# The weighted sum over nine taps: the last four tiles of each tap are added by VectorE behind the next product, and GpSimd has no part in it

## The chip, the cores and the metric

The kernel runs on one core of one Trainium2 chip. Its time is the device time of one execution in microseconds; of several executions the median is given. A profile comes from one further execution, whose own time is given beside its span. TensorE does the matrix products, VectorE (DVE), ScalarE (ACT) and GpSimd (POOL) the elementwise work, and SyncE issues most transfers.

## The reference, cut to what matters

A vision transformer of two layers on 64 images of 36 tokens (2304 tokens of 192 features). The change lies in the first layer's attention, a convolution whose nine weights per token and head are computed from the token itself. Each token's output is the weighted sum of the values of its nine neighbours; it is then added to the residual and normalised.

```python
def _sdconv(query, dw_w, pw_w, pw_b, ak_w, ak_b, pt_w, pt_b):   # H, K = 12 heads, 9 taps; 16 features a head
    ...
    kern = jnp.einsum('blhi,hki->blhk', ca, ak_w) + ak_b.reshape(H, K)
    w = jax.nn.softmax(kern, axis=-1)
    v = query @ pt_w.T + pt_b
    vp = jnp.pad(v, ((0, 0), (PAD, PAD), (0, 0)))
    idx = jnp.arange(l)[:, None] + jnp.arange(K)[None, :]
    win = vp[:, idx]
    winh = win.reshape(b, l, K, H, IPG)
    out = jnp.einsum('blkhd,blhk->blhd', winh, w).reshape(b, l, d)
    return out
...
h = _L0_tok_ref(x, ...)                                # patches to tokens
h = _layernorm(h + _L0_attn_ref(h, ...), axis=-1)      # the stage of the change
h = _layernorm(h + _L0_ffn_ref(h, ...), axis=-1)       # 8 experts, top 2, and a shared one
h = _layernorm(h + _L1_attn_ref(h, ...), axis=-1)      # attention over the 64 images
h = _layernorm(h + _L1_ffn_ref(h, ...), axis=-1)       # 8 experts, top 2
```

## The kernel before, in words

The tokens lie in `h` as 128 partitions by NT = 18 tiles of D = 192 float32 numbers. The kernel is a row of blocks, one for each part of the network: `patch_embedding`, `dynamic_convolution`, `experts` (which first runs `normalise` on the sum), `attention`, `experts`, `normalise`. In a block each engine has an instruction stream written out by hand. The streams are ordered among each other by semaphores alone, and all engines meet at the end of a block before any starts the next.

The change is in `dynamic_convolution`, from line 749 on. By then `v` holds the values with four tiles of neighbours on either side (22 tiles), and `kern` the softmaxed weights. For each of the K = 9 taps:

- VectorE multiplies 18 tiles of `v`, shifted by the tap, with the tap's weights into one of two buffers `prod[k % 2]` (L754, one instruction of 128x3456 elements). Call it product k.
- TensorE adds the first TS = 14 tiles of `prod` up over the taps in PSUM: a matmul with the identity for each pair of tiles, seven float32 matmuls in the source and 14 in the trace, into `banks` (L800). Call it tap k on TensorE.
- GpSimd adds the other four tiles onto `h` in place (L680, one instruction of 128x768 elements). Call it add k.

Because there are two buffers, product k waits until buffer k % 2 has been read by both readers: `prod_used >= k - 1` (add k-2 is done) and `prod_summed >= k - 1` (tap k-2 on TensorE is done):

```python
if k >= 2:
    dve.wait_ge(prod_used, k - 1)
    dve.wait_ge(prod_summed, k - 1)
```

After the ninth tap VectorE waits for TensorE and adds `banks` onto the first 14 tiles of `h` (L759). With that the block ends. The next block's first work is again on VectorE: the statistics of `h` (L499), then normalisation. Its first transfers (router, constants and expert weights, L869 to L873) are issued by SyncE after the block's end. SyncE's own stream in `dynamic_convolution` ends with the wait for the clearing of `slots` (L807, issued at the block's start).

Of the kernel before, what the change touches and what calls it, by code (L numbers as in the profile page):

```python
# [22 lines left out]
ALU = mybir.AluOpType  # L23
# [18 lines left out]
H, K, IPG = 12, 9, 16  # L42
# [562 lines left out]
def dynamic_convolution(nc, dr, h, xh, xl, ident, ones16, slots, fill):  # L605
# [4 lines left out]
    with ctx:  # L610
# [11 lines left out]
        prod = [sb(f"prod{u}", [P, NT, D]) for u in range(2)]  # L622
        banks = pst("banks", [P, 7, 512])
        pw, pk, pv = ([banks[:, b] for b in bs] for bs in ((0, 1), (2, 3, 4), (5, 6)))
        TS = 7 * NT // 9
# [4 lines left out]
        k_done, k_out, v_done, v_out, centred, exp_done, halo, prod_done, prod_used = (  # L630
            sem(n) for n in ("k_done", "k_out", "v_done", "v_out", "centred", "exp_done", "halo", "prod_done", "prod_used"))
# [5 lines left out]
        @block.sync  # L637
        def _(sp):
            sp.dma_start(wst[:], dr["dc_w"]).then_inc(w_in, 16)
            sp.dma_start(wdw[:], dr["dc_dw"]).then_inc(bias_in, 16)  # L640
            sp.dma_start(wpb[:], dr["dc_pwb"]).then_inc(bias_in, 16)
            sp.dma_start(akb[:], rows(dr["dc_akb"], P)).then_inc(bias_in, 16)
            sp.dma_start(ptb[:], rows(dr["dc_ptb"], 1)).then_inc(bias_in, 16)
            clear_slots(sp, slots, fill, filled)

            sp.wait_ge(v_out, NT + AHEAD)
            sp.wait_ge(edges, 1)
            with nc.allow_non_contiguous_dma(reason="rows of other partitions"):
                sp.dma_start(v[1:P:2, 0:PAD, :], v[0:P:2, NT:NT + PAD, :]).then_inc(halo, 16)
                sp.dma_start(v[0:P:2, NT + PAD:NTP, :], v[1:P:2, PAD:2 * PAD, :]).then_inc(halo, 16)  # L650
            sp.wait_ge(filled, 16 * RING)

        @block.gpsimd
        def _(pool):
            ch = Chain(pool, plink)
            nc.gpsimd.memset(xa[:, 0:PAD, :], 0.0)
            nc.gpsimd.memset(xa[:, NT + PAD:NTP, :], 0.0)
            nc.gpsimd.memset(v[:, 0:PAD, :], 0.0)
            nc.gpsimd.memset(v[:, NT + PAD:NTP, :], 0.0).then_inc(edges, 1)
            nc.gpsimd.memset(xb[:, 0:PAD, :], 0.0)  # L660
            ch.link(nc.gpsimd.memset(xb[:, HT + PAD:HTP, :], 0.0))

            ch.link(nc.gpsimd.tensor_tensor(xb[0:DB, PAD:HTP, :], xh[0:DB, 1, 0:HT + PAD], xl[0:DB, 1, 0:HT + PAD], ALU.add))
            ch.link(nc.gpsimd.tensor_tensor(xb[DB:P, 0:HT + PAD, :], xh[DB:P, 1, HT - PAD:NT], xl[DB:P, 1, HT - PAD:NT], ALU.add))
            odd, even = slice(1, P, 2), slice(0, P, 2)
            ch.link(nc.gpsimd.tensor_tensor(xb[0:DB, 0:PAD, odd], xh[0:DB, 1, NT - PAD:NT, even], xl[0:DB, 1, NT - PAD:NT, even], ALU.add))
            ch.link(nc.gpsimd.tensor_tensor(xb[DB:P, HT + PAD:HTP, even], xh[DB:P, 1, 0:PAD, odd], xl[DB:P, 1, 0:PAD, odd], ALU.add))
            nc.gpsimd.sem_inc(xb_done, 1)

            for n, (g, t0) in enumerate(CH):  # L670
                pool.wait_ge(c_hi, n + 1)
                c = (ca, cb)[g]
                o = NT * g + t0
                nc.gpsimd.tensor_tensor(csl[:, o:o + 3, :], c[:, t0:t0 + 3, :], csh[:, o:o + 3, :], ALU.subtract).then_inc(c_lo, 1)

            for k in range(K):
                pool.wait_ge(prod_done, k + 1)
                if k:
                    pool.wait_ge(prod_used, k)
                nc.gpsimd.tensor_tensor(h[:, TS:], h[:, TS:], prod[k % 2][:, TS:], ALU.add).then_inc(prod_used, 1)  # L680

        @block.scalar
        def _(act):
            act.sem_inc(v_out, AHEAD)
# [17 lines left out]
        @block.vector  # L702
        def _(dve):
            ch = Chain(dve, link)
            dve.sem_inc(k_out, 3)
            dve.wait_ge(bias_in, 64)
            dve.wait_ge(w_hi, 1)
            ch.link(nc.vector.scalar_tensor_tensor(wl[:], wst[:], WS, wh[:], ALU.mult, ALU.subtract))

            ch.link(nc.vector.tensor_scalar(pth[:], ptb[:], WS, None, ALU.mult))  # L710
            nc.vector.scalar_tensor_tensor(ptl[:], ptb[:], WS, pth[:], ALU.mult, ALU.subtract)
            nc.vector.tensor_copy(wh[DB:P, O_PT + D:], wl[DB:P, O_PT + D:]).then_inc(w_ready, 1)


            dve.wait_ge(edges, 1)
            odd, even = slice(1, P, 2), slice(0, P, 2)
            ch.link(nc.vector.tensor_tensor(xa[:, PAD:PAD + NT, :], xh[:, 0], xl[:, 0], ALU.add))
            ch.link(nc.vector.tensor_copy(xa[:, 0:PAD, odd], xa[:, NT:NT + PAD, even]))
            ch.link(nc.vector.tensor_copy(xa[:, NT + PAD:NTP, even], xa[:, PAD:2 * PAD, odd]))
            for x, c, n, g, done in ((xa, ca, NT, 0, conv_a), (xb, cb, HT, 1, conv_b)):  # L720
                if g:
                    dve.wait_ge(xb_done, 1)
                ch.link(nc.vector.tensor_scalar(c[:], x[:, 0:n, :], wdw[:, g, 0:1], None, ALU.mult))
                for k in range(1, K):
                    ch.link(nc.vector.scalar_tensor_tensor(c[:], x[:, k:k + n, :], wdw[:, g, k:k + 1], c[:], ALU.mult, ALU.add))
                nc.vector.engine_nop().then_inc(done, 1)
            for n, (g, t0) in enumerate(CH):
                x, c = ((xa, ca), (xb, cb))[g]
                dve.wait_ge(pw_done, n + 1)
                nc.vector.scalar_tensor_tensor(c[:, t0:t0 + 3, :], pw[n % 2][:, 0:3 * P].rearrange("p (t q) -> p t q", t=3), wpb[:, g:g + 1],  # L730
                                               x[:, PAD + t0:PAD + t0 + 3, :], ALU.add, ALU.mult).then_inc(ca_done, 1)
            with dve.Fori(0, HT // 3) as i:
                for j in range(3):
                    t = 3 * i + j
                    dve.wait_ge(k_done, t + 1)
                    nc.vector.scalar_tensor_tensor(kern[:].rearrange("p (a t) k -> p a t k", a=2)[:, :, bass.ds(t, 1), :].rearrange("p a b k -> p a (b k)"),
                                                   pk[j][:, 0:2 * H * K].rearrange("p (a k) -> p a k", a=2), 1.0 / WS,
                                                   akb[:].rearrange("p (a k) -> p a k", a=1).to_broadcast([P, 2, H * K]), ALU.mult, ALU.add).then_inc(k_out, 1)
            dve.wait_ge(k_out, HT + 3)

            k3 = kern[:].rearrange("p t (h k) -> p (t h) k", k=K)
            wide = lambda a: a[:].rearrange("p (n a) -> p n a", a=1).to_broadcast([P, NT * H, K])
            ch.link(nc.vector.tensor_reduce(mx[:], k3, AX, ALU.max))
            nc.vector.tensor_tensor(k3, k3, wide(mx), ALU.subtract).then_inc(centred, 1)
            dve.wait_ge(exp_done, 1)
            ch.link(nc.vector.tensor_reduce(rs[:], k3, AX, ALU.add))
            ch.link(nc.vector.reciprocal(rs[:], rs[:]))
            ch.link(nc.vector.tensor_tensor(k3, k3, wide(rs), ALU.mult))
            dve.wait_ge(halo, 32)
            for k in range(K):  # L750
                if k >= 2:
                    dve.wait_ge(prod_used, k - 1)
                    dve.wait_ge(prod_summed, k - 1)
                nc.vector.tensor_tensor(prod[k % 2][:].rearrange("p t (h d) -> p (t h) d", d=IPG),  # L754
                                        v[:, k:k + NT, :].rearrange("p t (h d) -> p (t h) d", d=IPG),
                                        k3[:, :, k:k + 1].to_broadcast([P, NT * H, IPG]), ALU.mult).then_inc(prod_done, 1)
            dve.wait_ge(prod_summed, K)
            two = h[:, 0:TS].rearrange("p (b t) d -> p b (t d)", t=2)
            nc.vector.tensor_tensor(two, two, banks[:, 0:TS // 2, 0:2 * D], ALU.add)  # L759
# [1105 lines left out]
```

## Time and profile before

| | us |
|---|---|
| median of 3 runs | 1297.62 |
| lowest, highest | 1295.67, 1299.86 |
| the profiled execution | 1293.82 |
| its span, first to last instruction | 1292.1 |
| mean granted TensorE clock | 0.835 |
| busy: TensorE, VectorE, ScalarE, GpSimd | 910.4, 801.6, 569.1, 513.2 |

The profiled execution is 3.8 us below the median of the three runs and 1.7 us above its own span. A line of the timeline gives start, duration, engine, line of the code, operation, output and inputs with their shapes, the number of instructions merged in it, and in brackets how long the engine had been idle before it and what ended that. PEld is TensorE's weight load; SPq is the issue of a transfer by SyncE. Neighbouring instructions of one line are merged in a wide view and stand alone in a narrow one. A clock of 1.00 is 2.4 GHz, one of 0.50 is 1.2 GHz.

### The profile page before, as it was taken

The numbers are of one execution on the slowest core, as the hardware profiler recorded it, in microseconds if no ns is written. First come the engines' busy times: TensorE is split into PE (matmuls) and PEld (weight loads), VectorE is DVE, ScalarE is ACT, GpSimd is POOL, SyncE is SP. The second block draws the span as 40 slices with busy tenths as digits, with TensorE's granted clock in tenths as the row PEclk, the third lists the DMA queues.
The fourth block names the chain that finished last, engine by engine and source line by source line (L and its number), as shares of the span: only waits on it lengthen the run. The fifth ranks groups of instructions, "written<-read, shape, count | busy, mean of one in ns | idle before, by whom it ended". The sixth has DMA issues, their size and how long they took to land. (4 is left out here: it accounts for less than half of the span.)

```text
span 1292.1 us, 25358 instructions
## 1 busy us (share of the span) xinstructions
PE 910.4 (70%) x8625; PEld 651.9 (50%) x8626; DVE 801.6 (62%) x1389; ACT 569.1 (44%) x1030; POOL 513.2 (40%) x495
## 2 busy tenths in 40 slices
PE   7875639348879999914688888887961009999980
PEld 6872225235545666613355555556751006777760
DVE  6967867676744444755278888889863533333335
ACT  2462210235533333415477777775554214444430
POOL 0133127527202222336455566654783661222221
PEclk9995559759989999957588889998795558999995
DMA  8406000215653222136000000000003531222215
GB/s 238 139 16 147 13 1 0 91 55 169 220 184 90 58 57 57 49 116 132 1 2 2 2 2 2 2 2 2 2 1 130 207 126 43 55 52 54 54 41 168
DMA packets 61641, 89.85 MB, mean 70 GB/s; under 512 B 19037, under 2 KB 53313, under 8 KB 59129
## 3 DMA queue, kind: packets, MB, share of 16 engines
q1 hardware_dynamic: 53696, 73.11, 19.6%
q0 software_dynamic: 7584, 15.62, 3.4%
q8 instruction: 53, 0.87, 0.3%
q14 instruction: 27, 0.22, 0.1%
q10 hardware_dynamic: 281, 0.04, 0.0%
HBM read 60.65 MB, written 27.69 MB: 68 GB/s over the span
## 5 line engine op out<-in xcount | busy, mean ns | idle before, releaser
L937 POOL DMA_INDIRECT sums<-f_ys,f_xb x86 | 85.1, 989 | 333.5 <-DVE f_ys L1109 313.7
L1099 DVE TENSOR_TENSOR f_gl<-f_pt,f_gh 128x512 f16<-128x512 f32 (+1 forms) x104 | 82.8, 796 | 117.5 <-ACT f_gh L987 117.5
L1163 PE MATMUL f_py<-f_w,f_gh 128*128 (+1 forms) x1004 | 118.8, 247 | 6.6 <-DVE h L1104 4.7
L931 POOL DMA_INDIRECT slots<-f_xr,f_pos x72 | 78.3, 1087 | 63.2 <-DVEq L1071 41.9
L1093 DVE SCALAR_TENSOR_TENSOR f_g<-f_ph,f_act 128x512 f32<-128x512 f32 x61 | 42.0, 689 | 91.1 <-ACT f_act L976 91.1
L1163 PEld LDWEIGHTS f_py<-f_w,f_gh 128*128 128x128 f16 x1004 | 88.2, 98 | 10.1 <-DVE f_gl L1099 4.9
L1695 POOL TENSOR_TENSOR at_qsl<-at_qs,at_qsh 128x864 f16<-128x864 f32 x32 | 58.3, 1822 | 79.4 <-ACT at_qsh L1525 62.1
L976 ACT ACTIVATE f_act<-f_ph 128x512 f32<-128x512 f32 x61 | 36.4, 597 | 119.4 <-PE f_ph L88 119.1
L1174 PE MATMUL f_pt<-ident,f_g 128*128 128x128 f32 x502 | 72.1, 273 | 12.1 <-DVE f_gl L1099 12.1
L987 ACT ACTIVATE f_gh<-f_pt 128x512 f16<-128x512 f32 (+1 forms) x104 | 71.3, 686 | 13.2 <-PE f_pt L1174 13.2
L1174 PEld LDWEIGHTS f_pt<-ident,f_g 128*128 128x128 f32 x502 | 60.6, 141 | 29.9 <-DVE f_g L1093 14.2
L1699 POOL TENSOR_TENSOR at_sm<-at_sm,at_rs 72x864 f32<-72x864 f32 x32 | 56.9, 1779 | 41.6 <-DVE at_rs L1623 41.6
L1181 PE MATMUL f_px<-ident,f_xb 128*128 128x128 f32 x86 | 24.4, 283 | 67.9 <-DMA f_xb<-slots 65.9
L1691 POOL TENSOR_TENSOR at_ss<-at_ss,at_sq 128x288 f32<-128x288 f32 x80 | 64.0, 801 | 17.3 <-ACT at_sq L1507 9.1
L84 PE MATMUL f_ph<-f_w,f_xsh 128*128 x172 | 62.4, 363 | 10.3 <-issue 6.9
L968 ACT ACTIVATE f_xsh<-f_px 128x256 f16<-128x256 f32 x86 | 33.0, 384 | 81.6 <-PE f_px L1182 81.6
L85 PE MATMUL f_ph<-f_w,f_xsl 128*128 x172 | 61.8, 359 | 0.0
L86 PE MATMUL f_ph<-f_w,f_xsh 128*128 x172 | 61.8, 359 | 0.0
L87 PE MATMUL f_ph<-f_w,f_xsh 128*128 x172 | 61.7, 359 | 0.0
L88 PE MATMUL f_ph<-f_w,f_xsl 128*128 x172 | 61.6, 358 | 0.0
L1163 PE MATMUL f_py<-f_w,f_gl 128*128 (+1 forms) x502 | 58.8, 247 | 0.0
L800 PE MATMUL dc_banks<-dc_prod,ident 128*128 128x384 f32 x126 | 43.9, 506 | 19.4 <-DVE dc_prod L754 19.4
(390 smaller groups left out, 2887.2 us busy)
## 6 DMA issues: line engine op xcount, KB each, us to landing
room<-in_f_w SPq DMA_DIRECT2D x9, 1408.0 KB, 7.1
room<-in_f_w SPq DMA_DIRECT2D x8, 1344.0 KB, 7.2
pp_x<-in_x SPq DMA_DIRECT2D x18, 480.0 KB, 3.5
f_xb<-slots SPq DMA_DIRECT2D x86, 96.0 KB, 1.9
slots<-fill SPq DMA_DIRECT2D x10, 679.0 KB, 13.7
f_xr<-sums SPq DMA_DIRECT2D x4, 1152.0 KB, 7.1
pp_wl<-in_tok_w SPq DMA_DIRECT2D x5, 720.0 KB, 14.7
f_xb<-slots SPq DMA_DIRECT2D x86, 33.0 KB, 1.9
```

What stands on the lines that cost most here:

```text
L84: nc.tensor.matmul(out, xh[:, 0], ah, start=start, stop=False)
L85: nc.tensor.matmul(out, xl[:, 0], ah, start=False, stop=False)
L86: nc.tensor.matmul(out, xh[:, 0], al, start=False, stop=False)
L87: nc.tensor.matmul(out, xh[:, 1], b, start=False, stop=False)
L88: return nc.tensor.matmul(out, xl[:, 1], b, start=False, stop=True)
L931: nc.gpsimd.indirect_dma_start(out=slots, out_offset=bass.IndirectOffsetOnAxis(ap=pos[:, a, t:t + 1], axis=0), in_=xr[:, a, t, :], in_offs ...
L937: nc.gpsimd.indirect_dma_start(out=sums, out_offset=bass.IndirectOffsetOnAxis(ap=xb[u][:, ROW + DB - 1:ROW + DB].bitcast(I32), axis=0), in ...
L987: nc.scalar.activation(gh[:, u % 2], pt[:].rearrange("p (m q) -> p m q", m=nm), ACT.Copy).then_inc(gh_done, 1)
L1099: TT(gl[:, u % 2], pt[:].rearrange("p (m q) -> p m q", m=nm), gh[:, u % 2], ALU.subtract).then_inc(gl_done, 1)
L1163: ins = nc.tensor.matmul(py[:, 0:D], a[:, v, k, :], w[:, e, o + k * D:o + (k + 1) * D], start=(j == 0 and k == 0), stop=(j == 2 and k == n ...
L1174: ins = nc.tensor.transpose(pt[:, k * P:(k + 1) * P], g[v][:, k * P:(k + 1) * P], ident[:])
L1691: nc.gpsimd.tensor_tensor(to, to, sq[k % NM - 1][:], ALU.add).then_inc(sq_used, 1)
```

## The change: the diff

The loop of GpSimd is taken out. VectorE gets the same nine additions with the same waits on `prod_done` and `prod_used`: add k-1 is issued behind product k, and add 8 behind add 7. The waits ahead of each product are unchanged, so that product k now waits for an addition of its own engine, the one issued just before it. TensorE's part, the buffers, the number of tiles on either side and the numbers computed are the same.

```diff
@@ GpSimd's stream
-            for k in range(K):
-                pool.wait_ge(prod_done, k + 1)
-                if k:
-                    pool.wait_ge(prod_used, k)
-                nc.gpsimd.tensor_tensor(h[:, TS:], h[:, TS:], prod[k % 2][:, TS:], ALU.add).then_inc(prod_used, 1)
-
@@ VectorE's stream
             dve.wait_ge(halo, 32)
+            def add_rest(k):
+                dve.wait_ge(prod_done, k + 1)
+                if k:
+                    dve.wait_ge(prod_used, k)
+                nc.vector.tensor_tensor(h[:, TS:], h[:, TS:], prod[k % 2][:, TS:], ALU.add).then_inc(prod_used, 1)
+
             for k in range(K):
                 if k >= 2:
                     dve.wait_ge(prod_used, k - 1)
                     dve.wait_ge(prod_summed, k - 1)
                 nc.vector.tensor_tensor(prod[k % 2][:].rearrange("p t (h d) -> p (t h) d", d=IPG),
                                         v[:, k:k + NT, :].rearrange("p t (h d) -> p (t h) d", d=IPG),
                                         k3[:, :, k:k + 1].to_broadcast([P, NT * H, IPG]), ALU.mult).then_inc(prod_done, 1)
+                if k:
+                    add_rest(k - 1)
+            add_rest(K - 1)
             dve.wait_ge(prod_summed, K)
             two = h[:, 0:TS].rearrange("p (b t) d -> p b (t d)", t=2)
             nc.vector.tensor_tensor(two, two, banks[:, 0:TS // 2, 0:2 * D], ALU.add)
```

## Rows read from the trace of the kernel before

**Rows 1.** Stretches: start:end, length, busy us (instructions) by engine, granted clock, DMA share, GB/s.
```profile
185.00:239.00 54.00, 43.94 (x126) 24.16 (x126) 38.95 (x12) 0.00 (x0) 37.30 (x10) 0.93 0.00 0
239.00:275.00 36.00, 10.50 (x162) 9.99 (x162) 27.11 (x80) 17.55 (x29) 15.29 (x13) 0.56 0.27 100
...
600.00:800.00 200.00, 153.14 (x1954) 100.68 (x1954) 141.08 (x164) 137.46 (x251) 115.19 (x96) 0.82 0.01 2
```
**Rows 2.** Waits from 185 to 240 us: engine and line, releaser, total us, times, longest.
```profile
DVE dc_prod L754 <- POOL h L680: 6.8, 4, 1.7
DVE h L759 <- PE dc_banks L800: 4.9, 1, 4.9
DVE dc_prod L754 <- PE dc_banks L800: 3.0, 2, 2.9
```
**Rows 3.** Timeline of VectorE, the nine products, the closing addition and the next block.
```profile
185.04 7.43 DVE L754 TENSOR_TENSOR dc_prod<-dc_v,dc_kern 128x3456 f32<-128x3456 f32 x2
195.35 4.36 DVE L754 TENSOR_TENSOR dc_prod<-dc_v,dc_kern 128x3456 f32<-128x3456 f32 x1 [2.88 <-PE dc_banks L800]
199.87 5.35 DVE L754 TENSOR_TENSOR dc_prod<-dc_v,dc_kern 128x3456 f32<-128x3456 f32 x1 [0.16 <-PE dc_banks L800]
205.14 3.75 DVE L754 TENSOR_TENSOR dc_prod<-dc_v,dc_kern 128x3456 f32<-128x3456 f32 x1
210.58 3.76 DVE L754 TENSOR_TENSOR dc_prod<-dc_v,dc_kern 128x3456 f32<-128x3456 f32 x1 [1.70 <-POOL h L680]
...
226.96 3.76 DVE L754 TENSOR_TENSOR dc_prod<-dc_v,dc_kern 128x3456 f32<-128x3456 f32 x1 [1.70 <-POOL h L680]
235.59 2.96 DVE L759 TENSOR_TENSOR h<-h,dc_banks 128x2688 f32<-128x2688 f32 x1 [4.87 <-PE dc_banks L800]
238.85 1.66 DVE L499 BATCH_NORM_STATS2 n_st<-h 128x6 f32<-128x192 f32 x6 [0.30 <-PEq L610]
```
**Rows 4.** Timeline of GpSimd: its additions of four tiles.
```profile
188.88 7.21 POOL L680 TENSOR_TENSOR h<-h,dc_prod 128x768 f32<-128x768 f32 x2 [25.50 <-DVE dc_prod L754]
199.79 1.81 POOL L680 TENSOR_TENSOR h<-h,dc_prod 128x768 f32<-128x768 f32 x1 [3.69 <-DVE dc_prod L754]
205.29 29.04 POOL L680 TENSOR_TENSOR h<-h,dc_prod 128x768 f32<-128x768 f32 x6 [3.69 <-DVE dc_prod L754]
```
**Rows 5.** Timeline of TensorE, matmuls (PE) and weight loads (PEld) of the sum.
```profile
188.86 15.69 PE L800 MATMUL dc_banks<-dc_prod,ident 128*128 128x384 f32 x42 [16.63 <-DVE dc_prod L754]
190.30 0.33 PEld L800 LDWEIGHTS dc_banks<-dc_prod,ident 128*128 128x128 f32 x1 [0.31 <-issue]
190.94 0.33 PEld L800 LDWEIGHTS dc_banks<-dc_prod,ident 128*128 128x128 f32 x1 [0.31 <-issue]
205.27 8.68 PEld L800 LDWEIGHTS dc_banks<-dc_prod,ident 128*128 128x128 f32 x28 [1.34 <-DVE dc_prod L754]
...
230.77 4.78 PE L800 MATMUL dc_banks<-dc_prod,ident 128*128 128x384 f32 x14 [0.68 <-DVE dc_prod L754]
```
**Rows 6.** The same table of stretches as rows 1, tap by tap.
```profile
188.86:195.35 6.49, 6.49 (x15) 3.73 (x16) 3.61 (x1) 0.00 (x0) 6.32 (x2) 0.75 0.01 3
221.50:226.96 5.46, 4.78 (x15) 2.58 (x14) 3.76 (x2) 0.00 (x0) 5.32 (x1) 1.00 0.00 0
```
**Rows 7.** VectorE's groups by shape: count, busy us, mean ns, idle before them.
```profile
L494 DVE TENSOR_TENSOR f_w<-h,f_w 128x768 f16<-128x768 f32 x3 | 2.9, 958 | 4.5 <-ACT f_w L548 4.5
L376 DVE TENSOR_TENSOR h<-h,pp_bias 128x576 f32<-128x576 f32 x1 | 0.8, 759 | 1.5 <-ACT h L255 1.5
L1638 DVE TENSOR_TENSOR h<-h,at_oh 128x576 f32<-128x576 f32 x2 | 1.5, 746 | 0.0
L1638 DVE TENSOR_TENSOR h<-h,at_ol 128x576 f32<-128x576 f32 x2 | 2.1, 1050 | 0.0
L1123 DVE TENSOR_TENSOR h<-h,f_xr 128x1152 f32<-128x1152 f32 x4 | 5.4, 1358 | 0.1
```
**Rows 8.** Timeline, two VectorE instructions linked by a semaphore of their own engine.
```profile
181.29 1.50 DVE L747 RECIPROCAL dc_rs<-dc_rs 128x216 f32<-128x216 f32 x1
182.83 2.18 DVE L748 TENSOR_TENSOR dc_kern<-dc_kern,dc_rs 128x1944 f32<-128x1944 f32 x1
```

## The prediction

> **What bounds the kernel now.** I read the table of stretches first, to find the stage and what else runs in it. From 185 to 239 us there is the sum alone: TensorE is busy 43.94 of 54 us, VectorE 38.95, GpSimd 37.30, ScalarE idle, no DMA [rows 1]. So the three engines of the change are all that can set this stage's length, and no transfer can hide a gain in it.
>
> Then the waits of the stage. Products wait 6.8 us for GpSimd, in four waits of 1.7 us, and 3.0 us for TensorE, in two waits [rows 2]. The timeline of VectorE says when: product 2 starts at 195.35 when TensorE's tap 0 is done, product 3 at 199.87 when tap 1 is done, and product 4 at 205.14 straight behind product 3. Products 5 to 8 start at 210.58, 216.04, 221.50 and 226.96, each released by a GpSimd addition, in steps of 5.46 us [rows 3].
>
> GpSimd's additions say why. The one at 199.79 takes 1.81 us; the six from 205.29 on take 29.04 in all, and one beside a product is busy for 5.32 of a step's 5.46 [rows 4, 6]. In a step of 5.46 us, 3.76 is the product and 1.70 VectorE's idleness. An addition advances only in the 1.70 us without a product. The reverse holds too: product 3, started while the short addition ran, took 5.35 us, 1.59 above the usual 3.76, and product 2, started in the last 0.74 us of addition 1 (188.88 + 7.21 = 196.09), took 4.36, 0.60 above it [rows 3, 4]. The two engines take turns; a step is the sum of their work, not the longer of the two. TensorE has 0.68 us of idleness per step and is close behind: its span for one tap is 4.78 us [rows 5].
>
> **What the change removes.** Nine GpSimd additions, of which VectorE's chain pays 1.70 us in each steady step, 0.60 in product 2 and 1.59 in product 3. The handshake to GpSimd goes with them.
>
> **What it adds.** Nine VectorE additions of 128x768 float32. The trace has the same size at 958 ns (one float16 output); float32 additions of 576 take 746 or 759 ns and of 1152 take 1358 [rows 7]. The line through 746 and 1358 gives 746 + 192 x 1.0625 = 950 ns at 768. I take 0.96 us. The low end is 0.95. The high end is from the slow form of the 576 addition, 1050 ns [rows 7], plus 192 x 1.06: 1.25 us; I keep it for the range only, as the other form of the same line takes 746 and nothing is left here for VectorE to take turns with.
>
> Handovers within VectorE. Add k-1 behind product k waits for nothing open (product k-1 and add k-2 are long done). Two products without an open wait between them took 7.43 us, not 2 x 3.76 = 7.52, so the second begins some 0.08 us before the first is recorded as ended; product 4 likewise at 205.14 against 199.87 + 5.35 = 205.22 [rows 3]. Product k+1 behind add k-1 must wait for that add; a linked pair shows 0.04 us between end and start (181.29 + 1.50 = 182.79, next 182.83) [rows 8]. Steady step after: 3.76 - 0.08 + 0.96 + 0.04 = **4.68 us**, against 5.46.
>
> **What is late next.** TensorE. Loads of two taps in a row took 8.68 us for 28, so 0.314 us each and 14 x 0.314 = 4.40 us per tap when it is fed; from tap 3's start at 205.27 to tap 5's at about 214.39 (product 5's end, 210.58 + 3.76, and 0.05) it needed at most 9.12 us for two, 4.56 each [rows 3, 5]. Both are under 4.68, so VectorE stays the bound, with 0.1 to 0.3 us of TensorE idleness per step. The reuse of buffers holds too: product k+2 comes 9.36 us after product k; tap k is done 3.76 + 0.05 + 4.78 = 8.59 us after product k starts.
>
> **The sum, start by start.** Until 195.35 nothing moves: tap 0 takes 6.49 us, as TensorE begins at 1.2 GHz (weight loads 0.64 us apart at 190.30 and 190.94, granted clock 0.75 in the stretch) and rises to 2.4 GHz within it [rows 5, 6]; add 0 falls into VectorE's 2.88 us wait and costs nothing. Product 2 starts at 195.35 and ends 199.11. Add 1 follows, so product 3 starts at 195.35 + 4.68 = 200.03, which is 0.16 later than now (tap 1 is done at 199.87 and doesn't bind any more). Products 4 to 8 follow in five steps of 4.68: product 8 at 200.03 + 23.40 = 223.43, against 226.96. That is **3.53 us earlier**. Tap 2 must be done for product 4 at 204.71: it ended at 204.55 with a start that waited for product 2 (now 0.6 earlier), so it is in time [rows 5]. Adds 7 and 8, 1.9 us, lie under tap 8 (4.78 us), which ends the stage as it does now, with the same 2.96 us of L759 behind it, and the next block starts 0.30 us after [rows 3, 5]. GpSimd's last addition ended before that tap already, at 205.29 + 29.04 = 234.33, so no end-of-block wait goes away beyond these 3.53 us.
>
> Behind the stage everything starts from the meeting of the engines, the weight loads included, and the transfers are still at that moment (DMA share 0.00 [rows 1]). So I carry the 3.5 us one to one to the end: 1293.82 - 3.5 = 1290.3 for an execution like the profiled one, and as this lies 3.8 us under the median of the three runs, 1297.62 - 3.5 = **1294.1 us** for the median, 0.27% less.
>
> A sentence of the Trainium skill speaks against adding instructions to VectorE. "VectorE: DVE Perf Modes", sections "The DRAIN you can't avoid" and "Rules for kernel authors", says that an op behind another waits until the pipeline is empty, so that the number of ops is to be kept low; it adds that an op which isn't held can start earlier. The two products at 7.43 us show the earlier start here [rows 3]; by the stricter reading the step would be as in the second case below.
>
> **The rivals.**
> - *A longer step, 4.78 us.* Without the overlap of 0.08 a step is 3.76 + 0.96 + 0.04 = 4.76; if TensorE can't start a tap before the last is wholly through, it is its 4.78. Product 3 at 200.11 to 200.13, product 8 at 200.13 + 23.9 = 224.03: 2.9 us saved, 1294.7. Against it: the 7.43 for two products, and 4.56 per tap above.
> - *A slow addition, 1.25 us.* Step 4.97, product 3 at 200.32, product 8 at 225.17: 1.8 us saved, 1295.8. For it only the 1050 ns form.
> - *More than expected.* If product k+1 needn't be 0.04 behind the add but overlaps like the products, the step is 4.56, equal to TensorE's: product 3 at 199.91, product 8 at 222.71, 4.3 us saved, 1293.3. Later stages can also come out luckier in the clock.
> - *Slower: TensorE's clock later on.* After the stage TensorE stands idle through the normalisation and the clock is at 0.56 in the mean to 275 us, 0.82 from 600 to 800 [rows 1]: it falls and rises repeatedly. Everything now reaches TensorE 3.5 us sooner, and a rise to 2.4 GHz may come later within a burst. The price of one such start is seen in tap 0: 6.49 us against 4.56, so 1.9 us [rows 6]. Two of them worse (3.9 us) cancel the gain and the result is above before; four and it is 1294.1 + 7.7 = 1301.8, slower by 0.3%. With two to four I put the case at 1299.5. Against it: the starts can as well come out better, and the engines keep their relative order.
> - *It doesn't do what it says*, if the 1.70 us were a handshake and not GpSimd's work: TensorE's completion would then hold products at its pace and the step is still 4.78, the first rival. That an addition alone takes 1.81 us speaks against it [rows 4].
>
> **How the numbers follow.** Forecast (3.5 us saved) 0.60; longer step 0.15; slow addition 0.06; more saved 0.10; slower by the clock 0.09. The runs of before spread over 4.2 us, so a median of three is uncertain by about 1.5 either way, and a change is told from none at about 0.3%, 3.9 us: the line to "faster" is 1293.7, only 0.4 below my value. Of the forecast some 0.42 falls beyond it, of the longer step a quarter, of the case with more two thirds, of the slow addition a tenth, and of the clock case nothing: 0.25 + 0.04 + 0.07 + 0.01 = 0.37, and I say 0.38 faster. Slower than 1301.5 is about half of the clock case and little else: 0.05. Within 0.3%: 0.57. The range is 1294.1 with 3.1 below (a case with more saved and luck in the median) and 3.9 above (the slow addition with its scatter, and part of the clock case): 1291.0 to 1298.0.
>
> **What would show each step.** L680 is gone from GpSimd and stands on VectorE with nine instructions of about 0.96 us. Products are all 3.76 us, the 4.36 and 5.35 gone. No wait of a product for GpSimd; the one wait for TensorE before product 2 stays, less add 0. Product starts from product 3 on are 4.68 us apart. TensorE's idleness before a tap falls from 0.68 to under 0.3 us. L759 starts near 232.1 instead of 235.59, if the stages ahead take the same. Wrong would be: additions over 1.1 us, steps above 4.8, waits of products for `dc_banks` beyond product 2, or a stage shorter by 3.5 us with a total that isn't.

## The result, and the profile after

| | before | after |
|---|---|---|
| median, first comparison (20 runs each) | 1294.36 | 1290.03 |
| lowest and highest of these | 1289.07, 1301.99 | 1285.91, 1296.38 |
| ratio after/before, 95% interval | | 0.996 [0.9945, 0.9974] |
| span of the profiled execution | 1292.1 | 1294.4 |
| first product to the next block's first instruction | 53.81 | 50.67 |

The kernel became faster by 0.4%, 5.2 us by this ratio; the two medians are 4.3 us apart. The forecast saving of 3.5 us (a ratio of 0.9973) lies inside the interval, near its end; the forecast time of 1294.1 does not agree with 1290.03, which is also below the low end of the range, 1291.0. One of the 35 further executions of the kernel before that are used below took 1519.78 us, in a slower state, and has no part in the ratios. The profiled execution after happens to have a longer span than the one before, although its stage is 3.14 us shorter: what comes behind the stage took 1053.3 us in the one (1292.1 - 238.85) and 1058.3 in the other (1294.4 - 236.13).

The timeline of VectorE in the changed kernel (start, duration, engine, line, operation; in brackets the idle time before it and what ended it), to be held against [rows 3]:

```profile
185.46 7.43 DVE L754 TENSOR_TENSOR dc_prod<-dc_v,dc_kern 128x3456 f32<-128x3456 f32 x2
192.80 0.95 DVE L748 TENSOR_TENSOR h<-h,dc_prod 128x768 f32<-128x768 f32 x1
196.26 3.76 DVE L754 TENSOR_TENSOR dc_prod<-dc_v,dc_kern 128x3456 f32<-128x3456 f32 x1 [2.50 <-PE dc_banks L803]
199.93 0.95 DVE L748 TENSOR_TENSOR h<-h,dc_prod 128x768 f32<-128x768 f32 x1
200.92 3.76 DVE L754 TENSOR_TENSOR dc_prod<-dc_v,dc_kern 128x3456 f32<-128x3456 f32 x1
...
224.23 3.76 DVE L754 TENSOR_TENSOR dc_prod<-dc_v,dc_kern 128x3456 f32<-128x3456 f32 x1
227.91 2.01 DVE L748 TENSOR_TENSOR h<-h,dc_prod 128x768 f32<-128x768 f32 x2
232.87 2.95 DVE L762 TENSOR_TENSOR h<-h,dc_banks 128x2688 f32<-128x2688 f32 x1 [2.94 <-PE dc_banks L803]
236.13 1.66 DVE L499 BATCH_NORM_STATS2 n_st<-h 128x6 f32<-128x192 f32 x6 [0.31 <-PEq L610]
```

Behind 196.26 VectorE never stops until the last addition. The products are all 3.76 us long; the 4.36 and 5.35 of [rows 3] are gone, and so are the four waits of 1.70. From 200.92 to 224.23 there are five steps, 4.66 us each. The waits of the stage (who waited for whom, total, times, longest), against [rows 2]:

```profile
PEld dc_banks L803 <- DVE dc_prod L754: 19.2, 7, 16.8
DVE h L762 <- PE dc_banks L803: 2.9, 1, 2.9
DVE dc_prod L754 <- PE dc_banks L803: 2.5, 1, 2.5
```

A product waits once, ahead of product 2, and no product for GpSimd. TensorE's weight loads now wait for products in most steps: VectorE sets the pace.

### The profile page after: what moved, and what is told of

The parts are those of the page before. It is cut to its first block and busy times, and to the rows that moved or that the text cites. A ratio compares the mean times of both kernels' runs of the same rounds, so it can differ in the third digit from the quotient of the medians.

```text
span 1294.4 us, 25358 instructions
## 1 busy us (share of the span) xinstructions
PE 908.9 (70%) x8625; PEld 649.9 (50%) x8626; DVE 808.4 (62%) x1398; ACT 569.0 (44%) x1030; POOL 476.1 (37%) x486
## 5 line engine op out<-in xcount | busy, mean ns | idle before, releaser
L1702 POOL TENSOR_TENSOR at_sm<-at_sm,at_rs 72x864 f32<-72x864 f32 x32 | 57.2, 1787 | 42.9 <-DVE at_rs L1626 42.9
```

## The experiments

Five of these kernels were timed by one execution each (the addition left out 1290.06 us, half of it on GpSimd 1287.69, GpSimd additions beside 1303.27, add k directly behind product k 1288.56, sixteen tiles 1303.42, against single runs of the kernel before between 1289.07 and 1301.99). Only their traces are read.

**The addition left out.** The GpSimd loop and VectorE's wait for `prod_used` are deleted from the kernel before; the last four tiles are not added.

```diff
-                nc.gpsimd.tensor_tensor(h[:, TS:], h[:, TS:], prod[k % 2][:, TS:], ALU.add).then_inc(prod_used, 1)
-                    dve.wait_ge(prod_used, k - 1)
```

> The kernel before with the addition of the last four tiles left out altogether (they are not added by any engine). Theory (VectorE and GpSimd take turns, so a step of 5.46 us was product 3.76 plus 1.70 of GpSimd): all nine products take 3.76 us, and TensorE becomes the bound with 4.4 to 4.56 us a step, waits of the products are for dc_banks. From the start of product 2 to that of product 8 about 27.4 us (31.61 before, 27.97 after the change). Rival (TensorE can't start a tap before the last one is wholly through): steps of 4.78 us, 28.7 us.

Its VectorE timeline:

```profile
214.06 3.76 DVE L747 TENSOR_TENSOR dc_prod<-dc_v,dc_kern 128x3456 f32<-128x3456 f32 x1 [0.76 <-PE dc_banks L793]
218.57 3.76 DVE L747 TENSOR_TENSOR dc_prod<-dc_v,dc_kern 128x3456 f32<-128x3456 f32 x1 [0.76 <-PE dc_banks L793]
```

Steps of 4.51 to 4.52 us, each ended by TensorE; product 2 to product 8 took 27.09 us (196.00 to 223.09), slightly under the expected 27.4. So TensorE's own pace is 4.515 us a tap, and a tap need not wait for the last to be wholly through (4.78). The change's 4.66 is 0.15 above the best that this division of work allows, whatever is done with the four tiles.

**Half the addition on GpSimd.** Two tiles in place of four; the other two are not added.

```diff
-                nc.gpsimd.tensor_tensor(h[:, TS:], h[:, TS:], prod[k % 2][:, TS:], ALU.add).then_inc(prod_used, 1)
+                nc.gpsimd.tensor_tensor(h[:, TS + 2:], h[:, TS + 2:], prod[k % 2][:, TS + 2:], ALU.add).then_inc(prod_used, 1)
```

> The kernel before, with GpSimd adding only the last two of its four tiles (128x384; the other two are not added). Theory (turns): an addition that has the other engine out of its way takes about 1.0 us instead of 1.8, a step is 3.76 + 1.0 = 4.7 us, and a product waits 0.9 to 1.0 us for GpSimd instead of 1.70. Rival (the 1.70 us were a handshake between the engines and not GpSimd's work): the wait stays 1.7 us and the step 5.46.

Its timeline, VectorE and GpSimd:

```profile
208.57 4.28 DVE L754 TENSOR_TENSOR dc_prod<-dc_v,dc_kern 128x3456 f32<-128x3456 f32 x1 [0.41 <-PE dc_banks L800]
213.11 4.43 DVE L754 TENSOR_TENSOR dc_prod<-dc_v,dc_kern 128x3456 f32<-128x3456 f32 x1 [0.26 <-PE dc_banks L800]
...
212.93 1.00 POOL L680 TENSOR_TENSOR h<-h,dc_prod 128x384 f32<-128x384 f32 x1 [3.69 <-DVE dc_prod L754]
```

The step came out as expected, 4.69 us, in the last two steps (213.11 to 217.79 and 222.48), and the rival's 5.46 did not; in the four steps before, the products waited longer for TensorE and came 4.51 to 4.54 us apart. The expected wait of 0.9 to 1.0 us for GpSimd is missing: no product waits for it any more, and the brackets name TensorE. The price is inside the products instead: the one at 213.11 begins while the addition at 212.93 runs, is recorded 0.67 us longer than 3.76, and with the 0.26 of idleness before it that makes 0.93, against the addition's recorded length of 1.00. A cost of taking turns is to be looked for in durations as well as in waits.

**GpSimd additions put beside the changed kernel**, on tiles nobody reads and nobody waits for.

```diff
+            for k in range(K):
+                pool.wait_ge(prod_done, k + 1)
+                if k:
+                    pool.wait_ge(beside, k)
+                nc.gpsimd.tensor_tensor(xb[:, 0:6, :], xb[:, 0:6, :], xb[:, 6:12, :], ALU.add).then_inc(beside, 1)
```

> The changed kernel, with nine GpSimd additions of 128x768 on tiles that nobody reads any more put beside it, each released by a product; VectorE waits for none of them. Theory (turns): VectorE and GpSimd can't both work, so either each GpSimd addition gets its 1.7 us at a handover and a step becomes 4.66 + 1.7 = 6.4 us (a product or an addition of VectorE recorded 1.7 longer), or VectorE, which never pauses for more than 0.04 us, keeps the turn and GpSimd's additions stretch to 4.7 us or more each and step stays 4.66. Rival (no taking of turns, only a handshake): steps stay 4.66 and each GpSimd addition takes 1.8 us.

Its timeline, VectorE and GpSimd:

```profile
200.48 0.95 DVE L754 TENSOR_TENSOR h<-h,dc_prod 128x768 f32<-128x768 f32 x1
201.46 5.25 DVE L760 TENSOR_TENSOR dc_prod<-dc_v,dc_kern 128x3456 f32<-128x3456 f32 x1
206.63 0.95 DVE L754 TENSOR_TENSOR h<-h,dc_prod 128x768 f32<-128x768 f32 x1
...
200.63 2.46 POOL L680 TENSOR_TENSOR dc_xb<-dc_xb 128x768 f32<-128x768 f32 x1 [3.69 <-DVE dc_prod L760]
```

Steps became 6.15 us, 1.49 above 4.66, with no semaphore between the two engines' work that could explain it. The GpSimd addition is released behind the product, stands while VectorE's addition runs, gets its turn in the 0.03 us between 201.43 and 201.46, and the product behind is recorded as 5.25 us. Its end at 203.09 leaves 3.62 us of the product's 5.25. So the turn-taking is shown directly, and the first of the theory's two forms holds; its figure of 6.4 was 0.25 too high. The Trainium skill has this in "SBUF — State Buffer", section "SBUF: two separate sides": VectorE instructions with two SBUF inputs and GpSimd instructions share a port pair that one of them holds for its whole instruction. The product of 5.25 us is what that looks like.

**Add k directly behind product k.**

```diff
-                if k:
-                    add_rest(k - 1)
-            add_rest(K - 1)
+                add_rest(k)
```

> The changed kernel with add k directly behind product k, for which it has to wait, instead of behind product k+1. Theory (an instruction without an open wait begins 0.08 us before the one ahead is recorded as ended): the overlap is lost, a step is 3.76 + 0.04 + 0.95 + 0.04 = 4.79 us against 4.66. TensorE (4.56) stays under it. Product 2 to product 8: 28.7 us against 27.97. Rival (the pipeline is always emptied between instructions and the records only overlap): the step stays 4.66.

Its VectorE timeline:

```profile
213.88 3.75 DVE L754 TENSOR_TENSOR dc_prod<-dc_v,dc_kern 128x3456 f32<-128x3456 f32 x1
217.66 0.96 DVE L748 TENSOR_TENSOR h<-h,dc_prod 128x768 f32<-128x768 f32 x1
218.54 3.75 DVE L754 TENSOR_TENSOR dc_prod<-dc_v,dc_kern 128x3456 f32<-128x3456 f32 x1
```

The step is 4.66 us as before, so this expectation missed and the rival's number came out. The rows speak against the rival's reason, though: a product and the addition behind it, from start to recorded end, take 4.62 us where the addition waits for nothing open (196.26 to 200.88 in the changed kernel) and 4.74 where it waits for the product (213.88 to 218.62). The addition starts 0.03 behind the product it waits for (217.63 to 217.66), but the next product, which now waits for nothing recent, starts 0.08 before the addition's recorded end (218.62, 218.54). One of the two handovers is linked in either order; I had counted the lost overlap and not the one won. The order of the additions is therefore of no account in the steady steps.

**Sixteen tiles on TensorE, two on VectorE** (`TS = 8 * NT // 9`, eight PSUM banks).

```diff
-        TS = 7 * NT // 9
+        TS = 8 * NT // 9
```

> The changed kernel with 16 tiles on TensorE and 2 on VectorE, instead of 14 and 4. Theory (TensorE is right behind VectorE: 14 matmuls in a step of 4.515 us when it is the bound, so 16 in 5.16): steps of 5.1 to 5.2 us, products wait for dc_banks, the stage is some 3 us longer than with the change. Rival (TensorE has room): steps of 3.67 + 0.55 + 0.04 = 4.26 us, the stage 3 us shorter.

Its VectorE timeline:

```profile
217.78 3.76 DVE L754 TENSOR_TENSOR dc_prod<-dc_v,dc_kern 128x3456 f32<-128x3456 f32 x1 [0.93 <-PE dc_banks L803]
222.94 3.76 DVE L754 TENSOR_TENSOR dc_prod<-dc_v,dc_kern 128x3456 f32<-128x3456 f32 x1 [0.93 <-PE dc_banks L803]
```

Steps of 5.16 us with every product from product 2 on waiting for TensorE, as expected; the stage took 57.2 us instead of 50.7, more than the 3 us longer that were expected. The six steps give 3.0 of it; the rest is ahead of product 2, which comes 12.29 us behind product 0 instead of 10.80, and behind the start of product 8, 13.91 us instead of 11.90. Twelve tiles were not run: with six tiles left to VectorE, whose addition then takes 1358 ns [rows 7], the step would be 3.76 - 0.08 + 1.36 + 0.04 = 5.08 us, an estimate. By that, fourteen tiles are the balance.

**The same kernels again.** The kernel before against itself, and the changed kernel twice more, edits none.

> The kernel before once more, unchanged, against itself. It shows what a comparison tells from nothing. Theory (the 3.3 us between the median of the three runs shown and the one of the twenty is scatter of the runs): ratio 1.000 with an interval that holds 1, median of the runs 1292 to 1297. Rival (something moves in one direction, as another chip): ratio off 1 by 0.2% or more beyond its interval.

> The changed kernel once more. Theory (the saving is that of the stage, 3.5 us, and passes one to one to the end): ratio 0.9973. Rival (the stages behind save 1.7 us more, as the first comparison of 0.996 would have it): ratio 0.996 again.

> The changed kernel a third time, to join with the ratios 0.996 and 0.9982 of the first two. Theory (the stage's saving of 3.1 to 3.5 us is all there is, the rest is scatter of the later stages): ratio 0.9973 within its interval, and the mean of the three close to it. Rival (later stages save on their own): ratio 0.996 or less.

| kernel | median (12 runs) | ratio to before, 95% interval |
|---|---|---|
| before, against itself | 1295.45 | 1.0013 [0.9994, 1.0032] |
| after, second comparison | 1290.64 | 0.9982 [0.9969, 0.9995] |
| after, third comparison | 1289.43 | 0.9972 [0.9949, 0.9995] |

The kernel before had medians of 1293.04 (35 runs) and 1295.41 (29 runs) beside them. The three ratios of the changed kernel, weighted by the inverse square of their intervals' widths, give 0.9972 with about 0.0009 either way: 3.6 us saved, 2.5 to 4.8. The stage was 3.1, 3.1 and 3.5 us shorter in the three profiles of the changed kernel. The rival of a further saving behind the stage isn't needed, though the 4.8 leaves room for one of over 1 us.

**The stage lengthened by a known piece.** One more product behind the closing addition, to a buffer nobody reads.

```diff
             nc.vector.tensor_tensor(two, two, banks[:, 0:TS // 2, 0:2 * D], ALU.add)
+            nc.vector.tensor_tensor(prod[1][:], v[:, 0:NT, :], v[:, 4:4 + NT, :], ALU.mult)
```

> The changed kernel with one more VectorE product of 128x3456, written to a buffer that nobody reads, behind the closing addition: it lengthens the stage by 3.76 us and changes nothing else. Theory (time of the stage passes one to one): 3.8 us over the changed kernel, ratio to before 1.0002 if the change saved 3.5. Rival (the stages behind gain on their own by GpSimd's shorter stream, not by starting earlier): ratio 0.999 or less.

Its VectorE timeline:

```profile
235.35 3.75 DVE L763 TENSOR_TENSOR dc_prod<-dc_v 128x3456 f32<-128x3456 f32 x1
239.41 1.66 DVE L499 BATCH_NORM_STATS2 n_st<-h 128x6 f32<-128x192 f32 x6 [0.31 <-PEq L610]
```

The stage became 54.03 us, 3.4 above that of the changed kernel, and the ratio 0.9996 [0.998, 1.0012] (median 1292.64), 0.0024 or 3.1 us above the joined 0.9972. In the same comparison the changed kernel had a median of 1290.64 (12 runs), 2.0 us lower, with a stage of 50.73 us. That fits one to one and a saving that comes from the stage's length alone, but the interval of 2 us either way holds the rival's 0.999 too.

**TensorE's clock brought up ahead of the sum**, with 20 float32 matmuls in its idle time, overwritten by tap 0.

```diff
+            pe.wait_ge(k_out, HT + 3)
+            for _ in range(20):
+                nc.tensor.matmul(banks[:, 0, 0:2 * D], ident[:], wst[:, 0:2 * D], start=True, stop=True)
             for k in range(K):
                 pe.wait_ge(prod_done, k + 1)
```

> The changed kernel with 20 matmuls on TensorE in its idle time ahead of the sum (results overwritten by tap 0), so that its clock is at 2.4 GHz when tap 0 starts. Theory: tap 0 takes 4.6 to 4.8 us instead of 6.5 to 7.0, product 2 starts 1.7 to 2.2 us earlier, and the rest follows: 1.7 to 2.2 us under the changed kernel, ratio to before 0.9958. Rival (the clock falls back in the 2 us between the last of them and tap 0): no change, ratio as that of the changed kernel.

Its timeline, TensorE and VectorE:

```profile
172.92 15.70 PE L802 MATMUL dc_banks<-dc_wst,ident 128*128 128x384 f32 x40 [0.58 <-DVE dc_kern L730]
...
193.85 3.76 DVE L754 TENSOR_TENSOR dc_prod<-dc_v,dc_kern 128x3456 f32<-128x3456 f32 x1 [0.41 <-PE dc_banks L806]
```

In the stage it does what was expected: product 2 comes 8.70 us behind product 0 instead of 10.80, and the stage is 48.57 us, 2.1 below the changed kernel's. The total doesn't show it: 0.998 [0.9963, 0.9996], median 1291.81, where 0.9958 was expected; that is just outside, and it is the ratio of the changed kernel in the same comparison (0.9982), as the rival had it, though not for the rival's reason. I can't settle this. In its profiled execution the attention block was one of the long ones (below), and the expert stage took somewhat longer: from the first to the last of the 61 VectorE instructions that write its tile `f_g` 257.7 us, against 255.8 to 256.6 in the three profiles of the changed kernel. But the kernel before itself had 254.9 and 257.6, so one execution doesn't tell giving back from scatter.

**The end cut in two**: product 8, tap 8 and the closing addition each in two pieces.

```diff
+                for i, j in ((0, NT),) if k < K - 1 else ((0, 8), (8, NT)):
+                    nc.vector.tensor_tensor(prod[k % 2][:, i:j, :]..., v[:, k + i:k + j, :]..., k3[:, i * H:j * H, k:k + 1]..., ALU.mult).then_inc(prod_done, 1)
...
+            for n, (i, j) in enumerate(((0, 4), (4, TS // 2))):
+                dve.wait_ge(prod_summed, K + n)
+                two = h[:, 2 * i:2 * j].rearrange("p (b t) d -> p b (t d)", t=2)
+                nc.vector.tensor_tensor(two, two, banks[:, i:j, 0:2 * D], ALU.add)
```

> The changed kernel, with the ninth product cut in two (8 and 10 tiles), TensorE's ninth tap and the closing addition cut likewise (4 and 3 pairs of tiles), so that the three overlap at the end. Theory (the stage's end is product 8, then tap 8 of 4.8 us, then the closing addition of 2.95, one behind the other): the end behind product 8 shrinks from 7.9 to about 5.0 us, the stage by 2.7, ratio to before 0.995 to 0.9955. Rival (adds 7 and 8, which lie under tap 8 now, come out and eat it): the stage shrinks by 1 us or less.

Its timeline, VectorE and the weight loads of TensorE:

```profile
224.33 3.83 DVE L755 TENSOR_TENSOR dc_prod<-dc_v,dc_kern 128x1536 f32<-128x1536 f32 x2
230.88 1.75 DVE L764 TENSOR_TENSOR h<-h,dc_banks 128x1536 f32<-128x1536 f32 x1 [0.79 <-PE dc_banks L806]
232.82 1.36 DVE L764 TENSOR_TENSOR h<-h,dc_banks 128x1152 f32<-128x1152 f32 x1 [0.18 <-PE dc_banks L806]
...
223.48 8.68 PEld L806 LDWEIGHTS dc_banks<-dc_prod,ident 128*128 128x128 f32 x28 [0.49 <-DVE dc_prod L755]
```

From product 8 to the next block it took 10.15 us against 11.90, so 1.75 saved and not 2.7; the total was 0.9964 [0.9946, 0.9983], an interval that holds the expected 0.995 to 0.9955 and the 0.9972 of the change alike. The half product came early for almost nothing: the 28 loads from 223.48 on are two taps without a break, that is, TensorE was still in tap 7 when the first half of product 8 was there. TensorE was the bound of the last two taps, which is one more sign of how near it is, and what paid was the cut of the closing addition: behind the last matmul 1.36 us are left of it and not 2.95.

**Both together.** The clock brought up and the end cut; the edits are the two above.

> The kernel with the cut end and 20 matmuls ahead of the sum that bring TensorE's clock up. Theory: both savings add, 2.1 and 2.7 us in the stage, from the first product to the next block's start 46 us against 50.7 with the change and 53.8 before, ratio to before 0.9935 to 0.994. Rival (as the timing of the warmed kernel, 0.998, would have it: what the early clock saves is given back in the expert stage): ratio that of the kernel with the cut end alone, 0.995.

Its VectorE timeline:

```profile
184.68 7.43 DVE L755 TENSOR_TENSOR dc_prod<-dc_v,dc_kern 128x3456 f32<-128x3456 f32 x2
...
231.50 1.66 DVE L499 BATCH_NORM_STATS2 n_st<-h 128x6 f32<-128x192 f32 x6 [0.31 <-PEq L610]
```

The stage is 46.82 us, 3.85 shorter than with the change and 7.0 shorter than before, where 46 was expected. The ratio is 0.9951 [0.9932, 0.9971], median 1289.38: faster than the kernel before, but above the expected 0.9935 to 0.994 and equal to the rival's 0.995. Against the change a gain isn't shown: in the same comparison the changed kernel had a median of 1289.43. The 61 instructions on `f_g` in the expert stage took 259.1 us here and 257.3 with the cut end, so in all three kernels whose stage ends earlier still the experts took longer than the 255.8 to 256.6 of the changed kernel. That is what giving back would look like. With one profile of each, and 254.9 and 257.6 for one and the same kernel, it stays open.

**Where the scatter sits.** Behind the stage all these kernels run the same instructions. The time from L499 to the end was 1050.7 to 1059.7 us over the 14 profiled executions, a spread of 9 us against a saving of 3. The 61 instructions on `f_g` of the expert stage spread by 4 of it (254.8 to 259.1 us, first to last start), the attention block by 7. Its softmax sums (32 of them, first to last start) and the stretch from 890 to 930 us (busy by engine, then granted clock), for the kernel before against itself:

```profile
L1621 DVE TENSOR_REDUCE at_rs<-at_sm x32: 1033/1040/1050, 645.3 to 942.7; 72x12 f32<-72x864 f32 x32
890.00:930.00 40.00, 31.12 (x416) 25.50 (x415) 34.72 (x79) 16.84 (x26) 23.01 (x25) 0.81 0.01 2
```

for the changed kernel, first profile:

```profile
L1624 DVE TENSOR_REDUCE at_rs<-at_sm x32: 1033/1039/1050, 640.1 to 937.8; 72x12 f32<-72x864 f32 x32
890.00:930.00 40.00, 33.67 (x471) 28.29 (x471) 33.65 (x81) 17.25 (x28) 25.85 (x28) 0.79 0.01 2
```

and third profile:

```profile
L1624 DVE TENSOR_REDUCE at_rs<-at_sm x32: 1033/1039/1051, 639.3 to 930.4; 72x12 f32<-72x864 f32 x32
890.00:930.00 40.00, 34.76 (x552) 29.27 (x551) 36.36 (x89) 19.69 (x36) 27.69 (x34) 0.93 0.01 2
```

297.4, 297.7 and 291.1 us, the short one with the higher clock at the end of the block. Over all 14 profiles the five with a granted clock of 0.91 to 0.94 there took 290.8 to 291.4 us, the one with 0.87 took 293.3, and the eight with 0.79 to 0.83 took 293.8 to 297.7. The blocks don't begin later or earlier in one class than in the other, and both classes occur with the same kernel. That the clock is the cause rather than a companion wasn't tried.

## Why the prediction was right or wrong

*The bound* was read rightly: GpSimd and VectorE taking turns, step 3.76 + 1.70. Three experiments bear it out: half the addition gives 4.69, none 4.515, one put beside adds 1.49.

*The addition on VectorE*: 0.96 forecast, 0.95 measured. *The step*: 4.68 forecast, 4.66 measured, and with it the overlap of 0.08 and the linked handover of 0.04. By the stricter reading of "The DRAIN you can't avoid" in the Trainium skill's "VectorE: DVE Perf Modes" the step would have been 4.76, and the rows at 199.93 and 200.92 show the earlier start instead: 0.09 before the product's recorded end at 200.02, and 0.04 after the addition's at 200.88.

*TensorE next*: forecast 4.40 to 4.56 a tap, measured 4.515; 0.1 to 0.3 us of slack forecast, 0.15 there. The low bound was a slip in reading: 8.68 us over 28 loads is 0.310 each and not 0.314, and either figure leaves out the pause between two taps. The trace of before has a tap that stands alone:

```profile
230.77 4.17 PEld L800 LDWEIGHTS dc_banks<-dc_prod,ident 128*128 128x128 f32 x14 [1.29 <-DVE dc_prod L754]
```

Two taps in a row took 8.68, so the second began 8.68 - 4.17 = 4.51 us behind the first, which is the pace that was measured.

*"Until 195.35 nothing moves"* was off by 0.2 to 0.8 us in the changed kernel's profiles. Product 2 comes 10.80 us behind product 0 there (10.86 and 10.47 in the others of the same kernel), against 10.31 and 10.09 before. In the first profile the weight loads show the clock rising a load later relative to tap 0. Before, and then after:

```profile
191.58 0.33 PEld L800 LDWEIGHTS dc_banks<-dc_prod,ident 128*128 128x128 f32 x1 [0.31 <-issue]
```

```profile
192.64 0.34 PEld L803 LDWEIGHTS dc_banks<-dc_prod,ident 128*128 128x128 f32 x1 [0.30 <-issue]
```

These are the last loads that stand by themselves before the quick ones, 2.72 us behind tap 0's first matmul before and 3.37 after. It is the reason why the first profile has 3.14 us saved in the stage and not 3.53: from product 2 to product 8 the saving was 3.64 (31.61 to 27.97). Why the rise falls later there is open, and it may be chance: the point moves from one execution to the next. Product 2 came 10.21 us behind product 0 with add k directly behind product k, 10.50 and 10.84 with the lengthened stage and the cut end, and 10.45 and 10.20 in the two kernels that take additions away from the kernel before.

*One to one to the end*: 3.6 us from the three comparisons, 3.5 forecast, and the lengthened stage agrees. That the two lie so close is in part luck, as the measured saving is only known to be between 2.5 and 4.8, and the kernel with the early clock gave less in the total (0.998, 2.6 us) than in the stage (53.81 - 48.57 = 5.2 us).

*The level* is the step that failed and put the result outside the range: "1297.62 - 3.5 = 1294.1 us for the median", with a median of three "uncertain by about 1.5 either way". The kernel before had a median of 1294.36 over 20 runs, 1293.04 over 35 and 1295.41 over 29. The three runs I started from, which are among the twenty, were 3.3 us high, twice the scatter that I allowed, with single runs between 1289.07 and 1301.99. Of the 4.1 us between 1294.1 and 1290.03 the level is 3.3 and the saving 0.8 (4.3 between the medians against 3.5). From 1294.36 the same sum gives 1290.9. The profiled execution at 1293.82 stood in the text as a fourth value 3.8 us lower, and I took it for an oddity instead of for evidence on the level. It would have helped little: the median of the four is 1296.6, and 1296.6 - 3.5 = 1293.1 is still 3 us too high. That 1293.82 - 3.5 = 1290.3 was within 0.3 us of the outcome is luck, as one execution can fall anywhere in those 13 us. The range took its width from the uncertainty of the saving and too little from that of the starting point.

*The verdict*: I gave 0.57 to "within 0.3%" and 0.38 to faster. The first comparison's 0.996 is beyond that line of 0.997, but its interval (0.9945 to 0.9974) reaches across it; the joined ratio of 0.9972 sits almost on that line, as forecast. The rival of a worse clock later on didn't come true as a shift; a lower clock does go with the longer attention blocks. The slow addition and the longer step didn't come true.

## What to carry to other kernels

When an idle engine is given a share of another's elementwise work, look whether both take turns: an idle time of about what the helper takes with nothing in its way (1.70 us here, 1.81 for the addition that began ahead of a product), and single instructions that are longer by about that, say so. Then the helper's work is on the path at the helper's price (here 1.70 us), and the busy engine does it cheaper itself (0.95 us and 0.04 for the handover), up to where the next engine binds, 4.515 us here. For a saving of a few tenths of a per cent the starting median wants as much care as the saving: three runs gave it only to some 3 us.

## What the runs showed of the hardware that was not expected

A VectorE that pauses for only 0.03 us still loses its turn to a waiting GpSimd instruction, and the loss is recorded as a longer VectorE instruction (5.25 for 3.76), not as a wait. A kernel's blocks far from any change can differ by 7 us from one execution to the next (290.8 to 297.7 in the attention), along with the clock that TensorE was granted at their end.
